# Values ahead of the turned probabilities, and the mask added by four 64x64 products

## The diff under test

In a step, TensorE now does the values of unit u-2 before the transposes of unit u-1. The mask is added by four products of 64x64 instead of two of 128x128: each head's two products read the mask in the same 64 partitions as that head's Q and K, one for each half of the output. The half of the mask that lies in the other partitions is read from a second copy with exchanged halves (`pens`), which two SBUF-to-SBUF DMAs make for each tile; the queue of these is the one that loads the weight tiles, the order in it is the copy for tile w and then the load for tile w+1.

```diff
+        pens = [bias_row[1 + i][:, 0:256].bitcast(BF16) for i in range(2)]
...
+            def swap_halves(w):
+                n = GROUPS[w // NT][1]
+                sp.wait_ge(s_pen, w + 1)
+                if w >= 2:
+                    sp.wait_ge(s_s, 8 * (w - 1))
+                for i in range(2):
+                    sp.dma_start(pens[w % 2][64 * i:64 * i + 64, 0:n], pen[w % 2][64 - 64 * i:128 - 64 * i, 0:n]).then_inc(s_pens[w % 2], 16)
+
+            load_tile(0)
+            load_tile(1)
             for w in range(NW):
-                load_tile(w)
+                swap_halves(w)
+                if 1 <= w < NW - 1:
+                    load_tile(w + 1)
...
+                if p == 0:
+                    pe.wait_ge(s_pens[w % 2], 32 * (w // 2 + 1))
                 for hh in range(2):
-                    mm(bs[hh][:, 0:n], identb[:, :], pen[w % 2][:, 0:n], start=False, stop=True).then_inc(s_s, 1)
+                    for to in range(2):
+                        a, b = 64 * hh, 64 * to
+                        last = mm(bs[hh][b:b + 64, 0:n], identb[a:a + 64, a:a + 64], (pen if hh == to else pens)[w % 2][a:a + 64, 0:n], start=False, stop=True)
+                    last.then_inc(s_s, 1)
...
+                if 2 <= u <= NU + 1:
+                    values(u - 2)
                 if 1 <= u <= NU:
                     transposes(u - 1)
-                if 2 <= u <= NU + 1:
-                    values(u - 2)
...
                 if w >= 2:
                     dve.wait_ge(s_s, 8 * (w - 1))
+                    dve.wait_ge(s_pens[w % 2], 32 * (w // 2))
```

More of the change, by code:

```diff
@@ L339, in gps_layer @@
         s_pen = sem("mask_ready")
+        s_pens = [sem(f"mask_halves_swapped{i}") for i in range(2)]
         s_s = sem("scores_ready")
```

## The computation

```python
scores = jnp.einsum('ehd,ehd->eh', q[origin], k[destination]) * SCALE
ws = scores * edge_weights
seg_max = jax.ops.segment_max(ws, origin, num_segments=N)
e = jnp.exp(ws - seg_max[origin])
denom = jax.ops.segment_sum(e, origin, num_segments=N)
att = e / (denom[origin] + 1e-16)
values = jax.ops.segment_sum(att[:, :, None] * v[destination], origin, num_segments=N)
values = (values.reshape(N, D) @ W1 + b1) @ W2 + b2
```

## Where the time went without the edit

| | |
|---|---|
| time, median of 3 (lowest to highest) | 877.81 us (876.49 to 878.43) |
| the profiled execution: its time, its span | 874.48 us, 872.6 us |
| TensorE matmul (PE) busy | 799.1 us, 92% |
| VectorE (DVE) busy | 583.4 us, 67% |
| ScalarE (ACT) busy | 342.6 us, 39% |
| GpSimd (POOL) busy | 461.4 us, 53% |
| mean granted TensorE clock | 0.976 |
| chain that ended last, by engine | PE 66%, DVE 15%, issue 7%, ACT 6% |

### One profiled run, no edit

How to read it: one execution, slowest core, us unless ns; L and a number is a source line. 1 busy time by engine, 2 the same in 40 slices (tenths; PEclk the granted TensorE clock), 3 DMA queues, 4 the chain that set the end, 5 groups by cost and what they waited for, 6 DMA issues and landing times.

```text
span 872.6 us, 13759 instructions
## 1 busy us (share of the span) xinstructions
PE 799.1 (92%) x4791; PEld 463.2 (53%) x4791; DVE 583.4 (67%) x1331; ACT 342.6 (39%) x794; POOL 461.4 (53%) x391
## 2 busy tenths in 40 slices
PE   2999997889999999799999999899999999999973
PEld 2554445444456444255555555555556766666651
DVE  3578493953232513377777788888989887788785
ACT  0311301031302231055555565455565655454463
POOL 1028787888878877878878877886400000000000
PEclk9989999999999999899999999999999999999978
DMA  7798959897465668033535344344461323323103
GB/s 221 183 376 282 318 150 305 243 348 230 113 214 171 200 190 303 6 101 111 186 101 176 122 136 162 101 148 147 134 218 66 128 94 104 142 85 106 64 1 118
DMA packets 69635, 144.02 MB, mean 165 GB/s; under 512 B 20537, under 2 KB 54251, under 8 KB 65599
## 3 DMA queue, kind: packets, MB, share of 16 engines
q1 hardware_dynamic: 47084, 119.42, 38.9%
q0 software_dynamic: 13344, 6.28, 6.5%
q10 hardware_dynamic: 9136, 17.39, 6.0%
HBM read 77.99 MB, written 64.77 MB: 164 GB/s over the span
## 4 chain that ended last, share of the span: by engine, by line
PE 66%; DVE 15%; issue 7%; ACT 6%; DMA 3%; ACTq 2%; DVEq 0%
PE bank L890 15%; PE bank L1099 9%; PE bank L884 8%; DVE AR L1538 8%; PE bank L1085 8%; PE bank L1117 8%; PE bank L1090 5%; PE bank L1145 4%; ACT AR L765 3%; DMA kv_rows<-AR 2%; PE bank L998 2%; PE bank L873 1%; DMA AR<-in_L_gnn_b_dram 1%; PE bank L949 1%; PE bank L987 1%
## 5 line engine op out<-in xcount | busy, mean ns | idle before, releaser
L514 POOL DMA_INDIRECT w_tab<-pay,idx x330 | 406.8, 1233 | 153.3 <-issue 152.7
L765 ACT ACTIVATE AR<-AR,nmx 128x512 f32<-128x512 f32 (+1 forms) x240 | 159.6, 665 | 178.0 <-DVE nmx L1542 149.9
L1538 DVE CUSTOM_DVE_ANT_0 AR<-bank,AR,MX 128x512 f32<-128x512 f32 (+1 forms) x160 | 151.4, 984 | 22.2 <-PE bank L1090 18.2
L1099 PE MATMUL bank<-ident,AR 128*128 128x128 f32 (+2 forms) x880 | 133.0, 281 | 14.2 <-ACT AR L765 11.0
L1085 PE MATMUL bank<-KT,QT 64*128 64x512 f32 (+1 forms) x480 | 117.9, 568 | 13.2 <-issue 7.3
L1099 PEld LDWEIGHTS bank<-ident,AR 128*128 128x128 f32 (+2 forms) x880 | 98.2, 139 | 59.7 <-ACT AR L765 44.7
L884 PE MATMUL bank<-AR 128*128 128x512 f32 (+1 forms) x288 | 108.7, 537 | 7.6 <-ACT QT L642 3.6
L1117 PE MATMUL bank<-AR,V 128*64 128x128 f32 (+1 forms) x1600 | 114.7, 281 | 0.1
L890 PE MATMUL bank<-AR 128*128 128x512 f32 x240 | 108.1, 606 | 2.5 <-ACT AR L696 2.5
L1538 DVE CUSTOM_DVE_ANT_0 AR<-bank,AR 128x512 f32<-128x512 f32 x80 | 83.9, 1087 | 36.7 <-PE bank L1090 27.8
L587 POOL DMA_INDIRECT AR<-kv_rows,xd x10 | 10.7, 1069 | 172.5 <-PE bank L1117 163.7
(11 more groups left out here) (250 smaller groups left out, 758.7 us busy)
## 6 DMA issues: line engine op xcount, KB each, us to landing
w_tab<-ztile SPq DMA_DIRECT2D x20, 2280.0 KB
AR<-w_tab SPq DMA_DIRECT2D x20, 2048.0 KB
AR<-w_tab SPq DMA_DIRECT2D x10, 1344.0 KB
w_tab<-ztile SPq DMA_DIRECT2D x3, 1800.0 KB
w_tab<-pay,idx POOLq DMA_INDIRECT x330
w_tab<-ztile SPq DMA_DIRECT2D x2, 1700.0 KB
kv_rows<-AR ACTq DMA_DIRECT2D x9, 256.0 KB
kv_rows<-V ACTq DMA_DIRECT2D x9, 256.0 KB
```

What stands on the lines that cost most here:

```text
L514: pool.indirect_dma_start(out=w_tab, out_offset=bass.IndirectOffsetOnAxis(ap=idx[:, k, j:j + 1], axis=0), in_=pay[:, k % RING, j, :], in_o ...
L765: act.activation(ws[u % 2][hh][:, 0:n], ws[u % 2][hh][:, 0:n], ACT.Exp, bias=nmx[:, u % 4, hh:hh + 1], accum_out=DG[g][:, c, 2 * p + hh:2 ...
L1099: last = nc.tensor.transpose(bank[2 + hh][0:rws, i * P:(i + 1) * P], ws[u % 2][hh][:, a:a + rws], ident[:, :])
L1538: v.tensor_tensor_reduce(out=ws[u % 2][hh][:, 0:n], in0=bank[SB[(2 * u + hh) % 3]][:, 0:n], in1=Wt[w % 2][:, 0:n, h], scale=1.0, scalar=MX ...
```

## A guess before measuring

It took TensorE to bound the attention, with VectorE close behind. From 877.8 us it took off 15 for the mask and 6 for the order and added 3 given back: about 860 us, between 849 and 873.

## Timing with the edit

Run time went up by 3.1%.

The changed kernel takes 903.32 us (median of 10 runs, 901.11 to 910.25) beside 878.05 us for the kernel before (10 runs): ratio 1.0307, 95% interval 1.0274 to 1.0339. It is 3.1% slower. The profiled execution took 907.27 us, its span is 905.5 us.

What follows compares the result with a forecast made beforehand.

Steps and rivals of the forecast that it cites:

- TensorE bounds the attention, VectorE is close behind.: In the attention, from about 380 us to the end: TensorE is the bound at 96% busy, VectorE next at 89%.
- The four products take 0.22 us instead of 0.44, worth 15 us.: In the attention's mask: four 64x64 products overlap and take half; about 23 us over all units, counted as 15 us.
- The order is worth 6 us.: In the attention: values ahead of transposes give the exponential about 1 us more, covering the transposes' waits; 6 us counted.
- 3 us are given back, through VectorE or a late exchanged copy.: In the attention: VectorE at about 94% stalls TensorE in some units, and the exchanged copy may come late; 3 us.
- The rival that I priced: In the attention's mask: small products do not overlap, each taking as long as a 128x128 one; about 919 us, slower 0.10.

## Looking back

### Why the prediction was wrong

The main cause of the outcome is the mask change beside GpSimd's scatters. With that change alone (the four small products, the second copy of the mask and its two DMAs for each tile) the kernel took 913.5 us instead of 879.4; with the small products but no second copy and no DMAs for it, it took 881.9 us beside 878.1, so that 30 of the 34 us come in with the copy and its DMAs. With the whole change but most of the scatters left out the kernel took 847.2 us, against 859.8 for the kernel before with the same left out. While scatters run, TensorE's results reach the engines that wait for them up to 2 us and more late, and the mask change makes that the rule: of the matched results of the traces, 101 of 136 are late in the changed kernel, 63 of 158 before, 96 of 129 with the mask change alone and 70 of 157 with the order alone. A tile beside the scatters then takes 19.4 us instead of 15.4.

Step by step:

- "TensorE bounds the attention, VectorE is close behind." This holds once the scatters are over: TensorE 95%, VectorE 89% between 660 and 760 us. Beside the scatters the changed kernel is bounded by neither (77% and 64% between 460 and 560 us). TensorE, ScalarE and VectorE wait there for one another by way of TensorE's late results.
- "The four products take 0.22 us instead of 0.44, worth 15 us." They do overlap. The timeline of the changed kernel, from the mask to the values behind it:

```profile
595.81 0.40 PE L1108 MATMUL bank<-AR,identb 64*64 64x512 bf16 x1
...
595.82 0.40 PE L1108 MATMUL bank<-AR,identb 64*64 64x512 bf16 x1
...
596.15 1.09 PE L1136 MATMUL bank<-AR,V 128*64 128x128 f32 x16
```

  All four start within 0.01 us. By the Trainium skill, "TensorE: Matmul & The Clock Gate", section "Measured speedup vs the span model", packed products take as long as one of them and about 4 ns for each further one; the starts here agree. Yet what follows the mask begins 0.34 us after it, so a unit of 512 columns saves 0.10 us and not 0.22. A unit of 336 columns saves 0.03 us: 0.295 us became 0.267. Over 80 and 40 units that is 9 us of TensorE's time and not the 23 that the working began with, nor the 15 that it counted. The term was mis-sized, and in the kernel's time less still is seen of it: in the last ten tiles (336 columns), where nothing disturbs it, it gave nothing in the old order (145.2 us with the mask change alone, 145.1 before) and 1 us in the new one (139.4 us with both parts, 140.3 with the order alone).
- "The order is worth 6 us." Right in direction: 10.3 us with the order alone (869.2 beside 879.4). The wait of the transposes fell from 14.2 to 1.1 us in the changed kernel. The order has a price that the working left out, beside late copies: with the two 128x128 products of before, the values begin 0.53 us after the mask, where the transposes began after 0.44:

```profile
641.86 0.60 PE L1090 MATMUL bank<-AR,identb 128*128 128x512 bf16 x2
642.39 1.09 PE L1117 MATMUL bank<-AR,V 128*64 128x128 f32 x16
```

  So beside the values the small products shorten this step by 0.19 us, of which 0.09 only makes good what the order had added.
- "3 us are given back, through VectorE or a late exchanged copy." This is the step that failed. It priced the DMAs only by the wait for their data, and that is indeed small: TensorE's products waited 0.2 us for it in all. The weight tiles, whose loads share a queue with the new copies, were never waited for either. The step took for granted that everything else in the stretch keeps its latency. The 34 us that the mask change cost by itself came through the latency of TensorE's results beside the scatters, for which the sum had no term.
- The rival that I priced, four products that don't overlap (919 us), would have given a time 16 us above the measured one, but for a reason that the trace refutes.

Part of the loss seems to follow from the rest: in the stretch where TensorE often stood waiting, its clock was lowered at times. Its granted clock was 0.98 from 380 to 460 us and 0.95 from 460 to 560, where it was 1.00 before the change. In the trace these are four stretches of 3.4 us at 1.2 GHz instead of 2.4, so up to 6.8 us of the 31.5 lost in tiles 2 to 10. A fifth began at 620.5 us; from 616 to 620 us TensorE had been busy for 1.7 us.

Not settled: by what the scatters hold TensorE's results back, why they do so in the attention and not in the projections (no late one of 131 events up to 350 us), and why it gets so much worse with a second copy that takes two DMAs of up to 64 KB for each tile. Bandwidth is not it. Between 611 and 620 us of the changed kernel the DMA engines moved next to nothing (0 to 18 GB/s in each microsecond looked at) and the results were late; from 660 to 760 us they moved 125 GB/s and none was.

### What to carry to other kernels

Before a saving on one engine is summed over a kernel, look at what runs beside it in each stretch, and measure the time from the end of a product to the start of its reader there; a reader that sits idle over a microsecond behind a finished product is a latency that the busy shares don't show. Make a change of two parts in two kernels: here the order alone was worth 1.2%, and the mask change hid it. Read the price of an operation as the step to what starts next, in each width that the kernel uses, and not from its share of the work: here that was 0.10 us saved and not 0.22, and 0.03 in the narrow tiles. The wait for its own data isn't all that a small helper DMA in a loop can cost: here that wait was 0.2 us, and the kernel with the copy and its DMAs lost 30 us more than without.

### What the runs showed of the hardware

- In the attention, TensorE's semaphore events came late only while GpSimd issued its scatters (indirect DMAs), one each 1.49 us; in the projections the scatters ran too and none was late. All 63 late ones of the kernel before, and 98 of 101 of the changed one, fell at 0.5 to 0.8 or 1.2 to 1.5 us after the start of one. Two late events often came about 0.71 us apart, or within 0.06 us where the work between them takes 0.44. The events of ScalarE and VectorE that the trace holds were within 22 ns of their records all the while.
- It differs between chips: the same kernel before took 878 to 879 us on one chip and 941 to 942 us on two others. The instants differ too: in the two traces of the DMAs alone, taken on those two, 43 and 44 of 65 late results fell at 0.15 to 0.35 or 0.9 to 1.1 us after a start, where none of the first chip's did.
- The profile names no releaser for part of such waits. This is the list of waits of the changed kernel between 380 and 640 us (engine and line, what it waited for, us in all, times, longest):

```profile
ACT AR L788 <- PE bank L1118: 61.6, 34, 3.9
ACT AR L788 <- remote: 59.8, 17, 4.5
DVE AR L1569 <- remote: 45.1, 27, 2.4
```

  "remote" sums to 104.9 us in these lines (110.3 in the whole list), and to 17.3 us with the order alone. In the kernel before, and in both kernels without most of the scatters, the same list has no such entry.
